# RWKV time mixing with a gated mixture of experts: the token-shift mixture split between ScalarE and VectorE, K projected in float32

## The chip, the core and the metric

The kernel runs on one core of a Trainium2 chip. The metric is the device time of one execution in microseconds. In the profile PE is TensorE, PEld its weight loads, DVE VectorE, ACT ScalarE, POOL GpSimd, SP the queue that issues most DMAs. PSUM has 8 banks here, used as `bank[:, n, :]`, each 128 partitions by 512 float32 columns.

## The reference

4096 tokens (4 sequences of 1024) with 256 channels. `xn` is the layer norm of x. Two branches read it: the time mixing (`s`) and a mixture of 8 experts with top-2 routing and a shared expert (`ffn`); the result is `x + s * silu(ffn)`.

```python
xt = layernorm(xn) * ln_w + ln_b
x_prev = shift of xt by one token, zero at the start of a sequence
K = (xt*mk + x_prev*(1-mk)) @ Wk.T
V = (xt*mv + x_prev*(1-mv)) @ Wv.T
R = sigmoid((xt*mr + x_prev*(1-mr)) @ Wr.T)
S_t = S_(t-1) * sigmoid(time_decay) + K_t        # a scan over the tokens
y = (R * ((S * exp(time_first) + K) * V)) @ Wo.T
s = xn + y
```

The routing takes the sigmoid of 8 logits per token, chooses one of two groups of experts, then the two best experts in it, and divides their scores by their sum. The two rows that a token gets among the experts' outputs are added with these weights.

## The kernel before

Stages, in order of time: both norms' statistics and the shared expert, by groups of 512 tokens (0 to 93 us); the routing on VectorE (93 to 117 us); time mixing over 8 groups of 512 tokens (to 238 us), during which GpSimd scatters the normed rows by expert into `sorted_rows`; 72 tiles of 128 sorted rows through the experts (to about 360 us); the sums, the gate and the output. Each engine has its own program, written out by hand; they meet only in semaphores (`wait_ge`), and each engine works its instructions off in the order written.

Time mixing keeps channels on the partitions: `xt[b]` is [128, 2 halves, 513], column 0 holding the token before the group. Group g uses buffer b = g % 2. For one group:

- ScalarE `set_z` applies the second norm's scale to four row tiles; TensorE `z_transposes` turns them into banks 0 and 1; ScalarE `set_xt` writes `xt` from there.
- GpSimd `difference` computes `diff[b] = xt - x_prev`. For odd groups it first copies the token at the edge from `xt[0]` to `xt[1]`.
- VectorE `mixture` makes `diff * m + x_prev` for K, R and V, in two halves each (L874). `mix_k`, `mix_r` and `mix_v` are one buffer each.
- K is projected by three float32r products: ScalarE `k_hi` rounds `mix_k`, VectorE `k_lo` (L879) takes what the rounding left off, TensorE multiplies high with high, high with low and low with high, 12 matmuls (`project_k`). R and V are projected in float32 (`project`, L1155), 4 matmuls, which the profile shows as 8 records.
- R has two halves that both go through bank 6. ScalarE `gate_r` empties it by a sigmoid between them.
- VectorE `scan` computes S over 512 tokens, then S * first + K into `rwkv`. `finish_rwkv` multiplies by V (L903), by the gate (L909), and makes `mid_lo` (L913) from ScalarE's `mid_hi` (`rwkv_hi`, L531).
- TensorE `y_out` multiplies by Wo, the group before's, between the halves of R. ScalarE `copy_y` takes the result to `y_new`, one buffer for all groups, and GpSimd `add_y` adds `y_new` to the normed rows.

`copy_y` of group g waits until `add_y` of group g-1 has read `y_new`:

```python
if pair == 0 and not first_:
    act.wait_ge(s_set, g)
```

`add_y` of a group also waits for its scatters, since they read the rows that it overwrites. GpSimd's order after the routing is: 8 scatters for each group (4 row tiles by 2 places), with `add_y(g - 2)` and `difference(g + 1)` ahead of group g's. It starts when the places are set (`places_set`).

In the routing VectorE works through small operations, each waiting for the one before (`link`). When `chosen` is known it makes the mixtures of group 0 (`meanwhile`), while TensorE counts the chosen per expert (L1141, L1142), then scans the counts (L694) to the places (L713) and the extra columns of the rows (L716). GpSimd sums the chosen scores beside it (L372 to L385). `route_rest` turns them into weights after group 0's scan.

Of the kernel before, what the change touches and what calls it, by code (L numbers as in the profile page):

```python
# [28 lines left out]
F32R = mybir.dt.float32r  # L29
# [44 lines left out]
def gated_time_mix_kernel(nc, x, vectors, bias, router, wk_wo, wr_wv, expert_w, out):  # L74
# [6 lines left out]
    with ExitStack() as ctx:  # L81
# [3 lines left out]
        def sem(name):  # L85
# [7 lines left out]
        wa_hi = sb("wa_hi", [P, 2, KC, C], F32R)  # L93
        wa_lo = sb("wa_lo", [P, 2, KC, C], F32R)
        wa = sb("wa", [P, 2, KC, C])
# [39 lines left out]
        last_s = sb("last_s", [P, KC])  # L135

# [3 lines left out]
        attn_stage = shared_out[:, shared_end - 2 * KC * C:shared_end].rearrange(  # L140
            "p (w k c) -> p w k c", w=2, k=KC)
# [9 lines left out]
        diff = [scratch[:, at:at + GK], sb("diff_odd", [P, GK])[:]]  # L151
        mix_k = scratch[:, at + GK:at + 2 * GK]
# [5 lines left out]
        mix_r = xring_flat[:, 0:GK]  # L158
        mix_v = xring_flat[:, XRING // 2 * ROW:XRING // 2 * ROW + GK]

        ET = EXPERTS * TILES
        rwkv_parts, y_parts, v_parts = [[a[:, n * ET:(n + 1) * ET] for n in range(4)] for a in (rwkv, y_new, mix_v)]
# [7 lines left out]
        logit_rows = diff[1][0:2 * EXPERTS, 0:GROUP]  # L170
# [11 lines left out]
            (diff[1], wa[:].rearrange("p w k c -> p (w k c)"), tables[:].rearrange("p a n -> p (a n)"))]  # L182
# [39 lines left out]
        table_set, scores_read, column_set = sem("table_set"), sem("scores_read"), sem("column_set")  # L222
        column_turned, weight_at_set, pool_step = sem("column_turned"), sem("weight_at_set"), sem("pool_step")

        z_set, zt_done, xt_set = sem("z_set"), sem("zt_done"), sem("xt_set")
        edge_set, diff_set = sem("edge_set"), sem("diff_set")
        mix_k_set, mix_r_set, mix_v_set = sem("mix_k_set"), sem("mix_r_set"), sem("mix_v_set")
        k_hi_set, k_lo_set, k_done = sem("k_hi_set"), sem("k_lo_set"), sem("k_done")
# [24 lines left out]
        def _(sp):  # L253
# [5 lines left out]
            sp.dma_start(attn_stage, wk_wo).then_inc(attn_in, 16)  # L259
            for e in range(0, EXPERTS, 4):  # L260
                sp.dma_start(stage[:, e:e + 4], expert_w[:, e:e + 4]).then_inc(experts_in, 16)
            sp.dma_start(wa[:], wr_wv).then_inc(wa_in, 16)
# [16 lines left out]
            sp.wait_ge(r_done, 2 * GROUPS)  # L279
            for r in range(XRING // 2):  # L280
                load_sorted(r, r, False)
            sp.wait_ge(v_done, 2 * GROUPS)
# [33 lines left out]
        def _(pool):  # L316
# [22 lines left out]
            nc.gpsimd.tensor_tensor(wa_lo[:], attn_stage, f32(wa_hi[:]), ALU.subtract).then_inc(attn_lo_set, 1)  # L339
# [4 lines left out]

            def difference(g):
                b = g % 2
                pool.wait_ge(xt_set, 2 * g + 2)
                if g >= 2:
                    pool.wait_ge(mix_v_set, 2 * g - 2)
                if b == 1:  # L350

                    nc.gpsimd.tensor_copy(xt[1][:, :, 0:1], xt[0][:, :, GROUP:GROUP + 1]).then_inc(edge_set, 1)
                    pool.wait_ge(edge_set, g // 2 + 1)
                nc.gpsimd.tensor_tensor(diff[b].rearrange("p (k t) -> p k t", k=KC), xt[b][:, :, 1:GROUP + 1],
                                        xt[b][:, :, 0:GROUP], ALU.subtract).then_inc(diff_set, 1)
# [8 lines left out]

            pool.wait_ge(edge_zero, 1)
            difference(0)


            pool.wait_ge(chosen_set, 1)
            product, steps = score_tmp, 0  # L370
            for n, is_one in enumerate((is_first, is_second)):
                ins = nc.gpsimd.tensor_tensor(product, is_one, scores, ALU.mult)  # L372
                for width in (ET // 2, ET // 4, ET // 8):
                    steps += 1
                    ins.then_inc(pool_step, 1)
                    pool.wait_ge(pool_step, steps)
# [953 lines left out]
```

## Time and profile before

| | |
|---|---|
| median of 3 runs | 424.78 us (424.3 to 425.84) |
| the profiled execution | 424.06 us, its span 422.2 us |
| VectorE busy | 335.7 us, 80% |
| TensorE busy | 290.9 us, 69% |
| GpSimd busy | 234.1 us, 55% |
| ScalarE busy | 204.0 us, 48% |
| time mixing over the groups, roughly | 117 to 238 us |

A busy share is an average over the stages. What counts for this change is which engine waits for which in the stretch from 93 to 240 us. A busy VectorE isn't always working: an instruction that waits for a resource of the chip after it was issued counts as busy and shows as a longer duration than its like.

### The profile page before, as it was taken

The numbers are of one execution on the slowest core, as the hardware profiler recorded it, in microseconds if no ns is written. First come the engines' busy times: TensorE is split into PE (matmuls) and PEld (weight loads), VectorE is DVE, ScalarE is ACT, GpSimd is POOL, SyncE is SP. The second block draws the span as 40 slices with busy tenths as digits, with TensorE's granted clock in tenths as the row PEclk, the third lists the DMA queues.
The fourth block names the chain that finished last, engine by engine and source line by source line (L and its number), as shares of the span: only waits on it lengthen the run. The fifth ranks groups of instructions, "written<-read, shape, count | busy, mean of one in ns | idle before, by whom it ended". The sixth has DMA issues, their size and how long they took to land.

```text
span 422.2 us, 6591 instructions
## 1 busy us (share of the span) xinstructions
PE 290.9 (69%) x1667; PEld 229.7 (54%) x1667; DVE 335.7 (80%) x716; ACT 204.0 (48%) x462; POOL 234.1 (55%) x213
## 2 busy tenths in 40 slices
PE   0365799973758887987989699999999996000000
PEld 0244677762526555655655389999999996000000
DVE  3767677769999999999999628887887875299981
ACT  3441667685325435444422256666666664253530
POOL 2112231312768978878788526666666667056761
PEclk9996699995699999999999879999999999555555
DMA  7989970000022121121112416777777662798122
GB/s 256 395 313 268 315 191 1 0 2 0 0 75 76 51 87 52 63 75 63 63 71 74 125 34 166 216 233 218 225 229 222 210 195 99 248 389 309 66 83 99
DMA packets 44142, 61.82 MB, mean 146 GB/s; under 512 B 4557, under 2 KB 35280, under 8 KB 43856
## 3 DMA queue, kind: packets, MB, share of 16 engines
q1 hardware_dynamic: 37152, 44.59, 34.3%
q0 software_dynamic: 6528, 16.86, 10.8%
q8 instruction: 14, 0.23, 0.2%
q14 instruction: 16, 0.13, 0.1%
q10 hardware_dynamic: 432, 0.02, 0.1%
HBM read 30.90 MB, written 31.60 MB: 148 GB/s over the span
## 4 chain that ended last, share of the span: by engine, by line
DVE 40%; PE 40%; issue 8%; ACT 4%; DMA 4%; POOL 1%; DVEq 0%; POOLq 0%; SPq 0%
PE bank L1036 10%; PE bank L1038 9%; PE bank L1037 9%; DVE xring L998 6%; DVE scratch L909 5%; DVE xring L874 4%; PE bank L1260 4%; DVE scratch L923 3%; PE bank L1155 2%; PE bank L1045 2%; DVE scratch L874 2%; DVE mid_lo L913 2%; DVE xring L790 2%; PE bank L1279 2%; DVE stats L750 2%
## 5 line engine op out<-in xcount | busy, mean ns | idle before, releaser
L411 POOL DMA_INDIRECT expert_rows<-scratch,dest x72 | 70.9, 985 | 38.2 <-issue 24.3
L399 POOL DMA_INDIRECT sorted_rows<-rows,place x64 | 71.1, 1110 | 22.0 <-issue 21.1
L1155 PE MATMUL bank<-xring,wa 128*128 128x512 f32 x128 | 61.0, 610 | 8.2 <-DVE xring L874 7.4
L1036 PE MATMUL bank<-wx_hi,in_hi 128*128 x144 | 46.9, 326 | 0.3 <-DVE in_lo L964 0.3
L964 DVE TENSOR_TENSOR in_lo<-bank,in_hi 128x256 fp32r<-128x256 f32 x72 | 30.4, 422 | 14.6 <-ACT in_hi L599 13.0
L1038 PE MATMUL bank<-wx_hi,in_lo 128*128 x144 | 40.7, 282 | 0.0
L1155 PEld LDWEIGHTS bank<-xring,wa 128*128 128x128 f32 x128 | 23.6, 194 | 31.3 <-issue 21.3
L1037 PE MATMUL bank<-wx_lo,in_hi 128*128 x144 | 40.6, 282 | 0.0
L342 POOL TENSOR_TENSOR wx_lo<-scratch,wx_hi x8 | 15.0, 1878 | 45.3 <-ACT wx_hi L466 45.3
L1036 PE MATMUL bank<-wx_hi,mid_hi 128*128 (+1 forms) x104 | 36.4, 350 | 1.7 <-DVE mid_lo L810 1.5
L599 ACT CAST in_hi<-bank 128x256 fp32r<-128x256 f32 x72 | 27.1, 376 | 13.1 <-PE bank L1260 13.1
L970 DVE TENSOR_TENSOR scratch<-bank,scratch 128x128 f32<-128x128 f32 x72 | 21.0, 291 | 13.8 <-ACT scratch L604 6.9
L604 ACT ACTIVATE scratch<-bank 128x128 f32<-128x128 f32 x72 | 20.0, 278 | 24.0 <-PE bank L1038 24.0
L1260 PE MATMUL bank<-ident,xring 128*128 128x128 f32 x144 | 28.2, 278 | 3.8 <-DMA xring<-sorted_rows 2.8
L1038 PE MATMUL bank<-wx_hi,mid_lo 128*128 (+1 forms) x104 | 30.3, 291 | 0.0
L1037 PE MATMUL bank<-wx_lo,mid_hi 128*128 (+1 forms) x104 | 30.0, 289 | 0.0
L1036 PE MATMUL bank<-wa_hi,mid_hi 128*128 128x256 f32 x64 | 22.7, 355 | 10.0 <-DVE mid_lo L913 10.0
L1036 PEld LDWEIGHTS bank<-wx_hi,in_hi 128*128 128x128 f32 x144 | 27.1, 188 | 1.7 <-issue 0.7
L1037 PEld LDWEIGHTS bank<-wx_lo,in_hi 128*128 128x128 f32 x144 | 27.3, 190 | 0.1
L1038 PEld LDWEIGHTS bank<-wx_hi,in_lo 128*128 128x128 f32 x144 | 27.1, 188 | 0.0
L1045 PE MATMUL bank<-ident,xring 128*128 128x128 f32 x64 | 11.2, 333 | 22.6 <-DVE xring L790 22.6
L909 DVE TENSOR_TENSOR scratch<-scratch 128x512 f32<-128x512 f32 x16 | 24.6, 1577 | 0.0
(184 smaller groups left out, 901.3 us busy)
## 6 DMA issues: line engine op xcount, KB each, us to landing
sorted_rows<-pad_row SPq DMA_DIRECT2D x1, 9288.0 KB, 34.7
xring<-sorted_rows SPq DMA_DIRECT2D x72, 129.0 KB, 2.2
rows<-x SPq DMA_DIRECT2D x4, 1024.0 KB, 10.2
wx_hi<-expert_rows SPq DMA_DIRECT2D x4, 1024.0 KB, 12.1
wx_lo<-expert_rows SPq DMA_DIRECT2D x4, 1024.0 KB, 13.4
scratch<-expert_w SPq DMA_DIRECT2D x2, 1536.0 KB, 12.4
scratch<-x SPq DMA_DIRECT2D x5, 512.0 KB
out<-scratch SPq DMA_DIRECT2D x5, 512.0 KB, 2.9
```

Of the source, the lines that this page charges most:

```text
L399: nc.gpsimd.indirect_dma_start(sorted_rows, bass.IndirectOffsetOnAxis(ap=place[:, t:t + 1], axis=0), rows[:, t, :], None).then_inc(scatter ...
L411: nc.gpsimd.indirect_dma_start(expert_rows, bass.IndirectOffsetOnAxis(ap=dest[:, r:r + 1], axis=0), yring[:, r % YRING, :], None, bounds_c ...
L599: nc.scalar.copy(in_hi[:, u % 2, 0:C], bank[:, u % 2, 0:C]).then_inc(e_hi_set, 1)
L874: nc.vector.scalar_tensor_tensor(to[:, cols], diff[b][:, cols], vec[:, which, k:k + 1], xt[b][:, k, 0:GROUP], ALU.mult, ALU.add).then_inc( ...
L909: nc.vector.tensor_tensor(rwkv[:, cols], rwkv[:, cols], r_gate[:, cols], ALU.mult).then_inc(rwkv_set, 1)
L964: nc.vector.tensor_tensor(in_lo[:, u % 2, 0:C], bank[:, u % 2, 0:C], f32(in_hi[:, u % 2, 0:C]), ALU.subtract).then_inc(e_lo_set, 1)
L998: nc.vector.scalar_tensor_tensor(acc[b][:, t, :], y_slots[b][:, n, t, C:2 * C], weight2[:, g * GT + t:g * GT + t + 1], acc[b][:, t, :], AL ...
L1036: nc.tensor.matmul(out_ap, hi_l, hi_r, start=first_, stop=False)
L1037: nc.tensor.matmul(out_ap, hi_l, lo_r, start=False, stop=False)
L1038: return nc.tensor.matmul(out_ap, lo_l, hi_r, start=False, stop=last_)
L1155: mm = nc.tensor.matmul(bank[:, bank_no, :], wa[:, w, k, d * P:(d + 1) * P], mixed[:, k * GROUP:(k + 1) * GROUP], start=k == 0, stop=k == ...
L1260: mm = nc.tensor.transpose(bank[:, u % 2, k * P:(k + 1) * P], xring[:, slot, k * P:(k + 1) * P], ident[:])
```

## The change

The mixture `xt*m + x_prev*(1-m)` is made in two parts. ScalarE multiplies `xt` by m into the mixture's buffer (`part`), VectorE adds `x_prev * (1 - m)` (`mixture`, with `rest` = 1 - m). GpSimd's difference, ScalarE's `k_hi` and VectorE's `k_lo` go; K is projected in float32 like R and V. ScalarE copies the edge token (`set_edge`). `mix_r` and `mix_v` have two buffers, `mix_k` one. GpSimd's `add_y` comes four groups behind the scatters instead of two (`ADD_LAG`). The sum of the chosen scores moves from GpSimd to `route_rest` on VectorE. The three mixtures of group 0 are made ahead of the picks, and TensorE counts the chosen behind K and R of group 0. VectorE alternates the products by V and by the gate, and finishes group g before the V mixture of group g+1. The loops are written out. The weights of K come with those of R and V in one transfer; the first four sorted tiles are loaded after R of group 6, the next after V of group 6.

```diff
+ADD_LAG = 4
...
             for g in range(GROUPS):
 
-                if g >= 2:
-                    add_y(g - 2)
-                if 1 <= g < GROUPS - 1:
-                    difference(g + 1)
+                if g >= ADD_LAG:
+                    add_y(g - ADD_LAG)
...
-            for g in range(GROUPS - 2, GROUPS):
+            for g in range(GROUPS - ADD_LAG, GROUPS):
                 add_y(g)
...
+            def part(to, done, which, g):
+
+                for k in range(KC):
+                    act.wait_ge(xt_set, 2 * g + k + 1)
+                    nc.scalar.mul(to[:, k * GROUP:(k + 1) * GROUP], xt[g % 2][:, k, 1:GROUP + 1],
+                                  vec[:, which, k:k + 1]).then_inc(done, 1)
+
+            def part_k(g):
+                if g >= 1:
+                    act.wait_ge(k_done, g)
+                part(mix_k[g % 2], k_part_set, mk, g)
...
-            def mix_group(g, b, before_=True, before2=True, after1=True, after2=True):
-
-                if after1 and before_:
-                    act.wait_ge(mix_v_set, 2 * g)
-                    set_xt(g + 1, 1 - b)
+            def mix_group(g):
+                before_, after1 = g >= 1, g + 1 < GROUPS
                 if before_:
                     rwkv_hi(g - 1)
-                if after2:
+                if after1:
+                    if before_:
+                        act.wait_ge(mix_v_set, 2 * g)
+                    set_xt(g + 1, (g + 1) % 2)
+                    if g % 2 == 0:
+                        set_edge(g + 1)
+                if g + 2 < GROUPS:
                     set_z(g + 2)
+                if after1:
+                    part_k(g + 1)
                 gate_r(g, 0)
+                if after1:
+                    part_r(g + 1)
                 if before_:
-                    copy_y(g - 1, 0, not before2)
+                    copy_y(g - 1, 0, g == 1)
                 gate_r(g, 1)
                 if after1:
-                    act.wait_ge(k_done, g + 1)
-                    k_hi(g + 1)
+                    part_v(g + 1)
                 if before_:
-                    copy_y(g - 1, 1, not before2)
+                    copy_y(g - 1, 1, g == 1)
...
-            def mixture(to, done, which, g, b):
-
+            def mixture(to, done, part_set, which, g):
+
+                if g % 2 == 1:
+                    dve.wait_ge(edge_set, g // 2 + 1)
                 for k in range(KC):
+                    dve.wait_ge(part_set, 2 * g + k + 1)
                     cols = slice(k * GROUP, (k + 1) * GROUP)
-                    nc.vector.scalar_tensor_tensor(to[:, cols], diff[b][:, cols], vec[:, which, k:k + 1],
-                                                   xt[b][:, k, 0:GROUP], ALU.mult, ALU.add).then_inc(done, 1)
...
+                    nc.vector.scalar_tensor_tensor(to[g % 2][:, cols], xt[g % 2][:, k, 0:GROUP], rest[:, which, k:k + 1],
+                                                   to[g % 2][:, cols], ALU.mult, ALU.add).then_inc(done, 1)
...
+            for g in range(GROUPS):
+                if g >= 1:
+                    mixture(mix_v, mix_v_set, v_part_set, mv, g)
+                scan(g, g % 2, g >= 1)
+                if g + 1 < GROUPS:
+                    mixture(mix_k, mix_k_set, k_part_set, mk, g + 1)
+                    mixture(mix_r, mix_r_set, r_part_set, mr, g + 1)
+                if g == 0:
+                    route_rest(dve, link)
+                finish_rwkv(g)
```

GpSimd's queue, from the places on, before. L399 is a scatter, L361 `add_y`, L354 `difference`, L352 the edge copy; the first eight scatters are those of group 0:

```order
L352 COPY scratch<-scratch 128x2
L354 TENSOR_TENSOR diff_odd<-scratch 128x1024
L399 DMA sorted_rows<-rows,place 9216x258 x8
L354 TENSOR_TENSOR scratch<-scratch 128x1024
L399 DMA sorted_rows<-rows,place 9216x258 x8
L361 TENSOR_TENSOR rows<-scratch,rows 128x4x256
L352 COPY scratch<-scratch 128x2
L354 TENSOR_TENSOR diff_odd<-scratch 128x1024
L399 DMA sorted_rows<-rows,place 9216x258 x8
```

The same queue in the changed kernel, where L367 is the scatter and L354 `add_y`:

```order
L367 DMA sorted_rows<-rows,place 9216x258 x32
L354 TENSOR_TENSOR rows<-scratch,rows 128x4x256
L367 DMA sorted_rows<-rows,place 9216x258 x8
L354 TENSOR_TENSOR rows<-scratch,rows 128x4x256
L367 DMA sorted_rows<-rows,place 9216x258 x8
```

The first addition stood behind 16 scatters and now stands behind 32; the differences are gone.

TensorE's order around the routing, before. L1134 are the transposes of group 0 and then of group 1, L1141 and L1142 the counts, the next rows K of group 0 (the first three of twelve matmuls):

```order
L1134 MATMUL bank<-ident,scratch 128x128 x8
L1141 MATMUL bank<-xring,before 128x256
L1142 MATMUL bank<-xring,ones 128x256
L1134 MATMUL bank<-ident,scratch 128x128 x8
L1036 MATMUL bank<-in_hi,wa_hi 128x512
L1037 MATMUL bank<-in_lo,wa_hi 128x512
L1038 MATMUL bank<-in_hi,wa_lo 128x512
```

In the changed kernel, where L1124 are both groups' transposes, the L1138 rows K, R and V of group 0, L1132 and L1133 the counts:

```order
L1124 MATMUL bank<-ident,scratch 128x128 x16
L1138 MATMUL bank<-scratch,wa 128x512 x4
L1138 MATMUL bank<-xring,wa 128x512 x4
L1132 MATMUL bank<-odd_mix_v,before 128x256
L1133 MATMUL bank<-odd_mix_v,ones 128x256
L1138 MATMUL bank<-xring,wa 128x512 x4
L1187 MATMUL bank<-ident,scratch 1x128
```

The counts moved behind the transposes of group 1, K and R. On VectorE the changed order of the same part, from the choice of a group of experts (L670) over the mixtures (L877) to the first pick:

```order
L670 TENSOR_TENSOR scratch<-scratch 128x128 x2
L877 SCALAR_TENSOR_TENSOR scratch<-scratch,rest 128x512 x2
L877 SCALAR_TENSOR_TENSOR xring<-scratch,rest,xring 128x512 x4
L678 TENSOR_REDUCE scratch<-scratch 128x32
L679 TENSOR_TENSOR tables<-scratch 128x256
```

Before, the mixtures of group 0 (four instructions, K and R) came behind all picks; now six come ahead of them.

## Rows read from the trace of the kernel before

**Rows 1.** Busy time by stretch: start and end, length, then each engine's (instructions), clock, DMA.
```profile
93.00:117.00 24.00, 13.83 (x47) 10.24 (x48) 22.18 (x53) 10.87 (x21) 10.32 (x13) 0.57 0.00 1
...
133.00:240.00 107.00, 92.35 (x388) 58.38 (x386) 101.84 (x119) 43.15 (x75) 88.32 (x70) 0.98 0.19 69
```

**Rows 2.** TensorE in order of time: start, duration, engine, line, tiles, [idle before].
```profile
158.16 1.04 PE L1134 MATMUL bank<-ident,scratch 128*128 128x128 f32 x8
158.95 0.48 PE L1036 MATMUL bank<-in_hi,wa_hi 128*128 128x512 f32 x1
...
161.82 1.88 PE L1155 MATMUL bank<-xring,wa 128*128 128x512 f32 x4
165.94 0.36 PE L1036 MATMUL bank<-wa_hi,mid_hi 128*128 128x256 f32 x1 [2.24 <-DVE mid_lo L913]
...
174.93 1.04 PE L1134 MATMUL bank<-ident,scratch 128*128 128x128 f32 x8
...
234.32 3.70 PE L1155 MATMUL bank<-xring,wa 128*128 128x512 f32 x8 [0.58 <-DVE xring L874]
...
241.86 0.55 PE L1036 MATMUL bank<-wa_hi,mid_hi 128*128 128x256 f32 x1 [0.30 <-DVE mid_lo L913]
```

**Rows 3.** VectorE in order of time, the pair of gate products L909, twice.
```profile
159.47 4.95 DVE L909 TENSOR_TENSOR scratch<-scratch 128x512 f32<-128x512 f32 x2
...
238.74 1.60 DVE L909 TENSOR_TENSOR scratch<-scratch 128x512 f32<-128x512 f32 x2
```

**Rows 4.** GpSimd in order of time: scatters, a difference (L354), an addition (L361).
```profile
117.66 1.20 POOL L399 DMA_INDIRECT sorted_rows<-rows,place  x1 [3.83 <-issue]
119.17 0.96 POOL L399 DMA_INDIRECT sorted_rows<-rows,place  x1 [0.30 <-issue]
...
128.75 1.89 POOL L354 TENSOR_TENSOR scratch<-scratch 128x1024 f32<-128x1024 f32 x1 [0.38 <-ACT scratch L521]
...
140.57 2.15 POOL L399 DMA_INDIRECT sorted_rows<-rows,place  x1 [0.30 <-issue]
...
159.21 2.20 POOL L361 TENSOR_TENSOR rows<-scratch,rows 128x1024 f32<-128x1024 f32 x1
```

**Rows 5.** VectorE in order of time in the routing, and the scan of group 0.
```profile
97.21 0.59 DVE L682 TENSOR_REDUCE scratch<-scratch 128x32 f32<-128x256 f32 x1
...
102.48 1.58 DVE L686 TENSOR_TENSOR scratch<-tables,scratch 128x256 f32<-128x256 f32 x1
104.10 0.42 DVE L689 TENSOR_TENSOR xring<-scratch 128x256 bf16<-128x256 f32 x1
...
109.03 0.67 DVE L694 TENSOR_TENSOR_SCAN xring<-tables,bank 128x256 f32<-128x256 f32 x1
...
112.03 2.09 DVE L709 TENSOR_TENSOR xring<-xring,scratch 128x256 f32<-128x256 f32 x1
...
116.59 0.19 DVE L716 TENSOR_SCALAR rows<-my_place 128x32 f32<-128x32 f32 x1
...
117.20 2.32 DVE L923 TENSOR_TENSOR_SCAN scratch<-decay,bank 128x512 f32<-128x512 f32 x2
```

**Rows 6.** ScalarE and TensorE in the routing, in order of time; last a stretch's busy times.
```profile
100.29 1.45 ACT L521 ACTIVATE scratch<-bank,vec 128x512 f32<-128x512 f32 x2 [2.06 <-PE bank L1134]
...
101.63 1.69 ACT L516 ACTIVATE scratch<-rows,rstd 128x256 f32<-128x256 f32 x4
...
104.98 1.91 PE L1134 MATMUL bank<-ident,scratch 128*128 128x128 f32 x8
...
109.25 0.76 PE L1036 MATMUL bank<-in_hi,wa_hi 128*128 128x512 f32 x1 [2.36 <-DVE in_lo L879]
...
116.88 1.96 PE L1155 MATMUL bank<-xring,wa 128*128 128x512 f32 x4 [0.78 <-ACT scratch L535]
...
105.00:113.60 8.60, 6.24 (x19) 4.96 (x19) 8.28 (x16) 3.98 (x7) 7.80 (x12) 0.50 0.00 0
```

**Rows 7.** ScalarE in order of time, a pair of casts of 512 columns.
```profile
145.56 1.22 ACT L531 CAST mid_hi<-scratch 128x512 fp32r<-128x512 f32 x2 [1.34 <-DVE scratch L909]
```

More of the change, by code:

```diff
@@ L1137, in _, with count_chosen @@
             z_transposes(0)
-            pe.wait_ge(chosen_set, 1)
-            nc.tensor.matmul(bank[:, 7, 0:ET], before[:], chosen, start=True, stop=True)
-            nc.tensor.matmul(bank[:, 7, ET:2 * ET], ones[:], chosen, start=True, stop=True).then_inc(counted, 1)
-            def project_k(d):
-                for k in range(KC):
-                    cols = slice(d * P, (d + 1) * P)
-                    tok = slice(k * GROUP, (k + 1) * GROUP)
-                    mm = product(bank[:, 2 + d, :], wa_hi[:, 0, k, cols], wa_lo[:, 0, k, cols],
-                                 in_hi[:, 0, tok], in_lo[:, 0, tok], k == 0, k == KC - 1)
-                return mm
+            def count_chosen():
+                pe.wait_ge(chosen_set, 1)
+                nc.tensor.matmul(bank[:, 7, 0:ET], before[:], chosen, start=True, stop=True)
+                nc.tensor.matmul(bank[:, 7, ET:2 * ET], ones[:], chosen, start=True, stop=True).then_inc(counted, 1)
             def project(w, d, bank_no, mixed):
@@ L1194, in mix_group @@
                 if not before_:
[L1196 to L1198 removed]
+                    count_chosen()
                 pe.wait_ge(mix_v_set, 2 * g + 2)
@@ L1202, in mix_group @@
                 for d in range(KC):
-                    project(1, d, 4 + d, mix_v).then_inc(v_done, 1)
+                    project(1, d, 4 + d, mix_v[g % 2]).then_inc(v_done, 1)
+                if not before_:
+                    pe.wait_ge(column_set, 1)
+                    nc.tensor.transpose(bank[0:1, 7, 0:P], small[:, COLUMN:COLUMN + 1],
+                                        ident[:]).then_inc(column_turned, 1)
             pe.wait_ge(attn_lo_set, 1)
@@ L1208, in _ @@
             pe.wait_ge(down_free, GROUPS + 1)
-            mix_group(0, 0, before_=False, before2=False)
-            mix_group(1, 1, before2=False)
-            with pe.Fori(0, (GROUPS - 4) // 2) as k:
-                mix_group(2 * k + 2, 0)
-                mix_group(2 * k + 3, 1)
-            mix_group(GROUPS - 2, 0)
-            mix_group(GROUPS - 1, 1, after1=False)
+            for g in range(GROUPS):
+                mix_group(g)
             pe.wait_ge(y_copied, 2 * GROUPS - 2)
```

176 lines of the change are left out of this document (67 added, 109 removed).

## The prediction, made before the changed kernel ran

> **What bounds the kernel now.** I read the stretches first, then the order of time of the time-mixing part, then who waits for whom, last GpSimd's queue. In the loop over the groups, 133 to 240 us, VectorE is busy 101.8 of 107.0 us and TensorE 92.4 [rows 1]: look there for which engine the other waits for. One group, from its transposes at 158.16 to the next group's at 174.93, takes 16.8 us. TensorE stands still in it twice: 2.24 us for VectorE's `mid_lo`, and for a mixture ahead of V, which cost 0.58 ahead of V of group 7 [rows 2]. Its own work is then 16.8 - 2.2 - 0.6 - 0.2 (hand-overs, my estimate) = 13.8 us. VectorE is the bound, and part of its time is no work: the pair of products in L909 takes 1.60 us at the loop's end, but 4.95 us from 159.47 on [rows 3], where GpSimd runs an addition from 159.21 [rows 4] and a difference behind it. In the routing ahead of the loop (93 to 117 us) VectorE is busy 22.2 of 24.0 us, TensorE 13.8 at a clock of 0.57 [rows 1]. GpSimd scatters from 117.66 on; nothing waits for the scatters before the loop ends.
>
> I name TensorE's pieces T (transposes), K, R, V (projections) and y (output product); R has two halves with bank 6 emptied between them.
>
> **Part 1, the routing.** The picks run from 97.21 to 104.52 [rows 5]. The change puts six mixture instructions ahead of them, and each needs ScalarE's part first. ScalarE writes `xt` of group 0 until 101.74 [rows 6]; six parts at 0.61, the mean of a pair of 512-column casts in 1.22 [rows 7], end at 105.4, the last mixture at 106.1. So VectorE stands still for some 5 us from 97.2. The picks cost 7.3 less 1.16, because one of them took 1.58 instead of 0.42 beside GpSimd's difference [rows 5], which is gone: 6.15. `chosen` is ready at 112.3, against 104.5 before.
>
> Now the counts. Before, they stand ahead of T of group 1. Now they stand behind K and both halves of R. `z` of group 1 comes after the six parts: 105.4 + 1.7 [rows 6] = 107.1. T takes 1.95 at the low clock, to 109.1. K is now 4 float32 matmuls, 8 records like V, which takes 3.70 with a modelled end [rows 2], so 3.45 until the next piece can start: 0.43 a record at full clock and 0.86 at half. In the profile T took 1.91 after an idle stretch, and the granted clock is 0.50 from 105 to 113.6, that is through T and most of K [rows 6]. TensorE is without work until T now too; T and K then follow each other without a gap, so I give T and a third of K the low level: K ends at 113.8 (2.8 records at 0.86, the rest at 0.43). With all of K low it is 116.0, with T and K at full clock 111.4. The first half of R (half of V's 3.45) ends at 115.5, the gate costs 0.78 [rows 6], the second half ends at 118.0, counts 0.6: 118.6. VectorE waits 6.3 us for them.
>
> From the scan of the counts to the places took 109.03 to 116.78 = 7.75; 1.66 of it was an addition of 0.43 that took 2.09 beside a difference [rows 5]; now 6.1. Places at 124.8, first scatter 0.9 later [rows 4, 5], 125.7 instead of 117.66: **+8.0**. The scan of group 0, at 117.20 before, is late by as much.
>
> **Part 2, the additions four groups late.** `y_new` is one buffer. ScalarE's copy of group 1's y waits for group 0's addition (`s_set`). That addition stood behind 16 scatters on GpSimd's queue; it now stands behind 32. Eight scatters take 117.66 to 128.75 = 11.1, or 1.39 each; undisturbed ones follow each other in 0.96 + 0.30 = 1.27 [rows 4]. I take 1.36, nearer the mean, since VectorE idles more than before in this stretch: 43.5, until 169.2. The addition is 2.2 [rows 4]: 171.4. Behind the waiting copy on ScalarE's queue are the second gate of group 2, the V part of group 3, the other copy; T of group 4 waits for that copy: 0.6 + 0.6 + 1.2 + 0.6 = 3.0. T of group 4 starts at 174.5 instead of 158.16: **+16.3**.
>
> Would it be that late anyway? Without the wait it would come at 158.2 + 8.0 + 2.6 (the chosen scores, now on VectorE: twice a 0.42 product and a 0.59 reduction, two small ones) - 2 x 1.6 (two groups at the new pace) = 165.6. So some 9 us of TensorE's idle time are the new wait.
>
> One scatter at 140.57 took 2.15 [rows 4]. The Trainium skill ("SBUF — State Buffer", section "SBUF: two separate sides") says that GpSimd can't write descriptors while VectorE runs an operation that takes both ports. By that rule a waiting VectorE would leave the scatters at their undisturbed pace, and the sum would be 2.9 us lower, 431. The trace before agrees in kind only, its 0.96 beside longer ones.
>
> **Part 3, the five groups left.** GpSimd's difference is gone, and so are VectorE's stalls behind it and the split of K. VectorE no longer decides; TensorE does: 13.8 plus K's 3.45 instead of 2.87 (158.95 to 161.82, [rows 2]) = 14.4 a group. ScalarE gains six parts of 0.61 and loses one cast. After the second product's cast it has `xt`, `z`, the K part and a gate, 5.1 us, before R's second half may start; TensorE fills these with T, K, R and half of y. By these durations only some 0.2 us cover it. I take 14.4; 13.6 for the last group, which has no T. After 9 us without work I take the clock at its low level, as in the routing after TensorE's idle there: T costs 1.9 instead of 0.8 and the first records of K 1.1 more, together 2.2. Together 2.2 + 4 x 14.4 + 13.6 = 73.4, V of group 7 ends at 247.9. Before, the same span was 158.16 to 238.0 = 79.8: **-6.4**. Next additions come every 8 x 1.39 + 2.2 = 13.3 us, faster than the groups, so they don't bind again.
>
> **Part 4, the hand-over to the experts.** The last product started 3.85 after V [rows 2]. Products and gates now alternate, so one half's gate product (0.8, half of a pair) no longer lies behind V's end, where ScalarE's cast of the other half covered part of it before; I take half: **-0.4**. Sorted rows are loaded a group earlier, scatters end near 220, so neither is waited for. The experts and the last stage are unchanged. The weight transfers before the routing move the same bytes; I put them at nothing, covered by the shared expert.
>
> **Sum.** 8.0 is inside 16.3. 16.3 - 6.4 - 0.4 = +9.5. The profiled execution took 424.06 us for a span of 422.2; 433.6. The median of the runs shown is 424.78, 0.7 higher; I say 434.0. Bounds: scatters 1.27 to 1.50 each, -2.9 to +4.5; counts with T and K at full clock, -2.4, or at half throughout, +2.2; a group 14.2 to 15.4 (ScalarE's chain instead of TensorE), -1 to +5; clock after the wait from no loss to twice the loss, -2.2 to +2.2.
>
> **Rivals.**
> - *The wait binds but costs little.* Clock up early, scatters at 1.27, no clock loss: 434.0 - 2.9 - 2.4 - 2.2 = 426.5, with 14.2 a group 425.7. For it: VectorE has less work, the undisturbed rows are many. Against: all must hold at once.
> - *Faster: the wait isn't on the path.* If the addition came before ScalarE wants to copy, T of group 4 starts at 165.6, then 71.2 without clock loss, end -1.4, hand-over -0.4: 422.3; with a routing less late by the 2.4 above 419.9. The mechanism is TensorE's pace of 14.4 instead of 16; it decides only if GpSimd has the addition done by about 160, hence a first scatter at 114 or a scatter in 1.0 us. Against: 32 scatters at the shortest pace are 40.6 us.
> - *More slower: additions fall on VectorE's path.* L909 shows that a product with both operands in SBUF waits for GpSimd's addition. Three more additions within the loop, 2.2 each, on products whose cast ScalarE needs for the next gate, of which only 0.2 is covered: up to +6.6, 440.6. For it: the 4.95 at L909. Against: by the times above the additions fall mostly into the scan, while VectorE has 2 us of idle. The Trainium skill ("SBUF — State Buffer", "Summary: rules for kernel authors") gives the rule: with two SBUF inputs on VectorE and a GpSimd operation that reads SBUF, the second one waits to the end of the first. That would hit the mixtures too, +2.2 each time.
>
> **How the numbers follow.** Forecast 0.70 (own range 429 to 438.5); costs little 0.12; faster 0.08; more slower 0.10. What a measurement can tell from no change is about 0.5%, 422.7 to 426.9. Faster by more: the third case's 0.08, less a bit, 0.07. Same: 0.07, from the little-cost case for the most part. Slower 0.86. The range 427.5 to 439.5 leaves out the faster case, half of the low one and part of the highest.
>
> **What would show it.** VectorE idle from 97 to 102 and from 112 to 118 waiting for TensorE; places at 124.8; 32 scatters in a row, then the addition near 169; ScalarE's copy L536 waiting some 12 us for GpSimd; T of group 4 near 174.5; then groups of 14.4 us with TensorE never waiting over 0.3 us; V of group 7 near 248. I am wrong if the copy doesn't wait for `s_set`, if groups 3 to 7 take 16 us, or if the loop ends before 240.

## The result and the profile after

The changed kernel takes **429.66 us** (median of 4 runs, 428.77 to 430.61) against 424.54 us of the kernel before beside it: ratio 1.0104, interval 1.0080 to 1.0127. A second, larger set of runs gave 428.9 against 425.06 us, ratio 1.0092 (1.0078 to 1.0106). The forecast was 434.0 us, +9.5 us. The sign and the path of the loss were right; its size was not: +6.0 us between the two profiled executions (430.07 against 424.06 us), and +5.1 and +3.8 us between the medians, where +9.5 had been said.

TensorE in the order of time, from V of group 2 on (start us, duration us, engine, line, operation, operands, count, and in brackets the idle time ahead with its releaser). L1124 is T, L1138 K, R and V, L1026 the first of y's products:

```profile
159.64 3.60 PE L1138 MATMUL bank<-xring,wa 128*128 128x512 f32 x8
172.78 1.97 PE L1124 MATMUL bank<-ident,scratch 128*128 128x128 f32 x8 [9.54 <-ACT scratch L536]
189.78 1.04 PE L1124 MATMUL bank<-ident,scratch 128*128 128x128 f32 x8
203.80 1.04 PE L1124 MATMUL bank<-ident,scratch 128*128 128x128 f32 x8
217.82 1.04 PE L1124 MATMUL bank<-ident,scratch 128*128 128x128 f32 x8
226.12 1.95 PE L1138 MATMUL bank<-xring,wa 128*128 128x512 f32 x4 [0.68 <-ACT scratch L529]
242.48 3.60 PE L1138 MATMUL bank<-odd_mix_v,wa 128*128 128x512 f32 x8
249.12 0.36 PE L1026 MATMUL bank<-wo_hi,mid_hi 128*128 128x256 f32 x1 [2.82 <-DVE mid_lo L912]
```

T of group 4 starts at 172.78 us, against 158.16 [rows 2], after 9.54 us without work, and what it waits for is ScalarE's copy to `y_new` (L536). From there on groups are 14.02 us apart (189.78, 203.80, 217.82), where one took 16.8 before. The stretch 133 to 240 us shows who works in it now (length, busy time and instructions of PE, PEld, DVE, ACT, POOL, granted clock, DMA share, GB/s):

```profile
133.00:240.00 107.00, 93.42 (x351) 53.72 (x350) 87.53 (x118) 60.33 (x111) 73.92 (x64) 0.95 0.24 83
```

VectorE, the bound before, is down from 101.8 to 87.5 us [rows 1]; TensorE still has only 93.4 of 107.0, and 9.5 of what is left is the wait. What led to the wait, engine by engine, first VectorE and TensorE in the routing, then GpSimd's first scatter and first addition and ScalarE's copies:

```profile
102.46 1.41 DVE L877 SCALAR_TENSOR_TENSOR scratch<-scratch,rest 128x512 f32<-128x512 f32 x2 [5.30 <-ACT scratch L501]
112.18 0.42 DVE L685 TENSOR_TENSOR odd_mix_v<-scratch 128x256 bf16<-128x256 f32 x1
107.11 1.94 PE L1124 MATMUL bank<-ident,scratch 128*128 128x128 f32 x8 [6.89 <-ACT scratch L484]
113.08 1.88 PE L1138 MATMUL bank<-xring,wa 128*128 128x512 f32 x4
117.53 0.27 PE L1132 MATMUL bank<-odd_mix_v,before 128*128 128x256 bf16 x1
117.95 0.69 DVE L689 TENSOR_TENSOR_SCAN odd_mix_v<-tables,bank 128x256 f32<-128x256 f32 x1 [5.35 <-PE bank L1133]
124.73 1.15 POOL L367 DMA_INDIRECT sorted_rows<-rows,place  x1 [32.39 <-DVE rows L711]
167.67 2.19 POOL L354 TENSOR_TENSOR rows<-scratch,rows 128x1024 f32<-128x1024 f32 x1
169.95 0.58 ACT L536 COPY scratch<-bank 128x512 f32<-128x512 f32 x1 [12.61 <-POOL rows L354]
172.14 0.58 ACT L536 COPY scratch<-bank 128x512 f32<-128x512 f32 x1
```

VectorE stands still 5.30 us for ScalarE's parts, then 5.35 us for the counts, which TensorE has behind R of group 0. The first scatter is at 124.73 us, 32 of them end at 167.67 us (1.342 us each), the addition ends at 169.86 us, and ScalarE's copy, for which ScalarE had stood still 12.61 us, runs at once.

### The profile page after: what moved, and what is told of

It reads as the page before. It is cut to its first block, busy times and chain, and to the rows that moved or that the text cites. A ratio compares the mean times of both kernels' runs of the same rounds, so it can differ in the third digit from the quotient of the medians.

```text
span 428.3 us, 6475 instructions
## 1 busy us (share of the span) xinstructions
PE 295.2 (69%) x1635; PEld 224.5 (52%) x1635; DVE 316.1 (74%) x715; ACT 223.9 (52%) x506; POOL 204.5 (48%) x191
## 4 chain that ended last, share of the span: by engine, by line
PE 51%; DVE 21%; POOL 9%; ACT 6%; issue 5%; DMA 4%; POOLq 0%; DVEq 0%; SPq 0%; ACTq 0%
PE bank L1138 11%; PE bank L1026 10%; PE bank L1028 9%; PE bank L1027 9%; POOL sorted_rows L367 8%; DVE xring L988 5%; PE bank L1240 4%; PE bank L1035 2%; DVE xring L790 2%; PE bank L1259 2%; DVE stats L750 2%; DMA wx_lo<-expert_rows 2%; PE bank L1124 2%; DVE xring L996 2%; DVE rows L1003 1%
## 5 line engine op out<-in xcount | busy, mean ns | idle before, releaser
L367 POOL DMA_INDIRECT sorted_rows<-rows,place x64 | 67.2, 1050 | 51.0 <-DVE rows L711 32.4
L1138 PE MATMUL bank<-scratch,wa 128*128 128x512 f32 x96 | 48.6, 653 | 5.4 <-DVE scratch L877 3.1
L1026 PE MATMUL bank<-wx_hi,in_hi 128*128 x144 | 47.0, 326 | 0.1
L1026 PE MATMUL bank<-wx_hi,mid_hi 128*128 (+1 forms) x104 | 36.4, 350 | 1.7 <-DVE mid_lo L810 1.5
L1138 PEld LDWEIGHTS bank<-scratch,wa 128*128 128x128 f32 x96 | 19.6, 214 | 26.9 <-issue 23.4
L354 POOL TENSOR_TENSOR rows<-scratch,rows 128x1024 f32<-128x1024 f32 x8 | 17.6, 2194 | 28.4 <-ACT scratch L536 28.3
L960 DVE TENSOR_TENSOR scratch<-bank,scratch 128x128 f32<-128x128 f32 x72 | 21.0, 291 | 13.6 <-ACT scratch L599 6.9
L1138 PE MATMUL bank<-xring,wa 128*128 128x512 f32 x64 | 29.6, 594 | 1.5 <-ACT scratch L529 1.5
L525 ACT CAST mid_hi<-scratch 128x512 fp32r<-128x512 f32 x16 | 9.8, 620 | 36.5 <-DVE scratch L908 36.5
L1240 PE MATMUL bank<-ident,xring 128*128 128x128 f32 x144 | 28.1, 277 | 0.7
L1026 PEld LDWEIGHTS bank<-wx_hi,in_hi 128*128 128x128 f32 x144 | 27.3, 189 | 1.5 <-issue 0.5
```

The lines of the kernel that those rows point to most:

```text
L367: nc.gpsimd.indirect_dma_start(sorted_rows, bass.IndirectOffsetOnAxis(ap=place[:, t:t + 1], axis=0), rows[:, t, :], None).then_inc(scatter ...
L960: nc.vector.tensor_tensor(h_t[:, (u - 1) % 2, :], bank[:, 2 + (u - 1) % 2, INNER:2 * INNER], silu_t[:, (u - 1) % 2, :], ALU.mult).then_inc ...
L1026: nc.tensor.matmul(out_ap, hi_l, hi_r, start=first_, stop=False)
L1138: mm = nc.tensor.matmul(bank[:, bank_no, :], wa[:, w, k, d * P:(d + 1) * P], mixed[:, k * GROUP:(k + 1) * GROUP], start=k == 0, stop=k == ...
L1240: mm = nc.tensor.transpose(bank[:, u % 2, k * P:(k + 1) * P], xring[:, slot, k * P:(k + 1) * P], ident[:])
```

## The experiments

Each stands beside the kernel before on the same chip. The theory (A): the late addition makes TensorE wait at T of group 4, and that wait, with the low clock behind it, is all of the loss and more. The rivals: TensorE or VectorE hold the groups anyway; the additions cost as much elsewhere. "Group 4 takes 14.02 us" means from T of group 4 to T of group 5.

### The lag alone: two groups, three groups

```diff
-ADD_LAG = 4
+ADD_LAG = 2
```

> The changed kernel with the addition two groups behind the scatters instead of four. Theory A (the new wait of TensorE at the transposes of group 4, for a y_new that the late addition has not let go, is the loss): the wait of 9.5 us at 172.8 us goes, the transposes of group 4 start where V of group 2 ends, at about 163.1 us, and the 2.1 us that the low clock behind the wait costs go with it: 430.1 - 9.7 - 2.1 = 418.3 us in a profiled execution, ratio to the kernel before 0.985. Rival B (the groups are held by VectorE or by TensorE's own work, and the wait only stands in front of that): 428 to 431 us, ratio 1.01. Rival C (the earlier additions land on VectorE's mixtures in groups 1 and 2 and cost as much as the wait): 423 to 427 us.

Measured: **416.05 us** against 425.37, ratio 0.9778 (0.9738 to 0.9818). TensorE's transposes, and below them the stretch 142 to 205 us:

```profile
148.22 1.04 PE L1124 MATMUL bank<-ident,scratch 128*128 128x128 f32 x8
162.26 1.04 PE L1124 MATMUL bank<-ident,scratch 128*128 128x128 f32 x8
176.28 1.04 PE L1124 MATMUL bank<-ident,scratch 128*128 128x128 f32 x8
```

```profile
142.00:205.00 63.00, 63.00 (x255) 37.09 (x254) 55.43 (x77) 43.23 (x82) 47.97 (x41) 1.00 0.21 75
```

No wait is left: TensorE is busy 63.00 of 63.00 us at full clock, and group 4 takes 14.02 us where it took 17.00 behind the wait. Theory A holds, B and C fall. At T of group 5 the gain is 189.78 - 176.28 = 13.5 us. Of these 3.0 us are the clock behind the wait (I had expected 2.1), 9.7 are the wait (from T of group 3 to T of group 4 took 23.74 us and now takes 14.04), and 0.8 us this execution was ahead already at T of group 3 (148.22 against 149.04 us), since its first transposes took 1.09 instead of 1.97 us, which the edit doesn't touch. The profiled executions are 14.4 us apart; the other 0.9 us are in group 6, where the changed kernel lost them behind an addition. So the profiled time, 415.69 us, is 2.6 us below what theory A gave.

```diff
-ADD_LAG = 4
+ADD_LAG = 3
```

> The changed kernel with the addition three groups behind the scatters. Theory A: 24 scatters at 1.34 us from 124.7 us end at 156.9 us, the addition at 159.1 us and the two copies behind it before 163.1 us, so TensorE waits little or not at all, and the time is that of the lag of two within 1 us, 418 to 420 us. If each group of lag is worth 8 scatters wherever it stands (rival B), the time is half way, 424 us.

Measured: 417.08 us, ratio 0.9800 (0.9761 to 0.9839). The addition starts at 156.55 us and ends at 158.75. ScalarE's copy, and T of group 4:

```profile
158.84 0.59 ACT L536 COPY scratch<-bank 128x512 f32<-128x512 f32 x1 [1.76 <-POOL rows L354]
162.80 1.04 PE L1124 MATMUL bank<-ident,scratch 128*128 128x128 f32 x8
```

ScalarE already waits 1.76 us for the addition here, but its second copy ends at 161.61 us, 1.2 us before T of group 4 needs the bank, so TensorE doesn't wait. The lag has a threshold, and it lies at the point at which TensorE needs the bank, a little behind the one at which ScalarE wants to copy: three groups still fit ahead of it, four don't. A price by the group of lag is refuted.

### The chain ahead of the wait, shortened

```diff
                 mm.then_inc(k_done, 1)
+                if not before_:
+                    count_chosen()
                 for d in range(KC):
                     pe.wait_ge(mix_r_set, 2 * g + 2)
...
-                if not before_:
-                    count_chosen()
```

> The changed kernel (addition four groups behind) with the two counts of the chosen experts right behind K of group 0 on TensorE instead of behind R. Theory A (the chain to the wait is counts, places, 32 scatters, addition, copies): the counts run at 113.2 instead of 117.6 us, the first scatter comes at 120.3 instead of 124.7 us, the transposes of group 4 at 168.4 instead of 172.8 us, and the end 4.4 us earlier: 425.7 us in a profiled execution, ratio 1.002. Rival B (the end is held by something else): no change, 429 to 431 us.

Measured: 424.48 us (10 runs), ratio 0.9975 (0.9958 to 0.9993), that is 1.2 points below the changed kernel's. GpSimd's first scatter and TensorE's transposes of groups 4 and 5:

```profile
120.47 1.15 POOL L367 DMA_INDIRECT sorted_rows<-rows,place  x1 [27.98 <-DVE rows L711]
168.79 1.97 PE L1124 MATMUL bank<-ident,scratch 128*128 128x128 f32 x8 [8.29 <-ACT scratch L536]
184.39 1.04 PE L1124 MATMUL bank<-ident,scratch 128*128 128x128 f32 x8
```

The first scatter is 4.3 us earlier and T of group 4 is 4.0 us earlier, as theory A says. Group 4 takes 15.60 instead of 17.00 us; that is the rest, and it is not the edit's doing: the unaltered kernel shows 15.43 us in another execution (below).

```diff
-            meanwhile()
             dve.wait_ge(table_set, EXPERTS + 2)
...
             nc.vector.tensor_tensor(chosen, is_first, is_second, ALU.add).then_inc(chosen_set, 1)
 
+            meanwhile()
             dve.wait_ge(counted, 1)
...
-                if not before_:
-                    count_chosen()
...
             pe.wait_ge(down_free, GROUPS + 1)
+            count_chosen()
             for g in range(GROUPS):
                 mix_group(g)
```

> The changed kernel (addition four groups behind) with group 0's mixtures on VectorE behind the choice of the experts instead of ahead of it, and the counts on TensorE between the transposes of groups 0 and 1. Theory A: the experts are chosen at 103.3 instead of 112.6 us, the counts run in TensorE's idle time, the mixtures end at 107.4 us before K of group 0 can start, the places are there at about 113.5 instead of 123.9 us and the first scatter at 114.3 us; the transposes of group 4 come 10.4 us earlier, at 162.4 us, and the low clock behind the wait mostly goes: 418 to 420 us, ratio 0.987. Rival B (end held by something else): 429 to 431 us. Rival D (the mixtures now make K late): K of group 0 starts past 110 us and the gain is 2 to 4 us smaller.

Measured: 419.35 us, ratio 0.9847 (0.9812 to 0.9882). First scatter at 114.74 us, 10.0 earlier; T of group 4 at 163.12 us, 9.7 earlier; K of group 0 starts at 109.48 us, so the later mixtures don't make it late (rival D). The time is as expected. One part is not: TensorE still waits 7.03 us (its group 3 came earlier too), and group 4 takes 17.08 us, so the 3 us of low clock stayed.

### Both edits, and one more

> Both edits of the runs before it: the addition two groups behind, and group 0's mixtures on VectorE behind the choice, with the counts between the transposes of groups 0 and 1. Theory A (TensorE's own work holds the groups once no wait for y_new is left): the transposes of group 3 start at about 141.9 us as with the second edit alone, those of group 4 one undisturbed group of 14.03 us later, at 155.9 instead of 162.3 us with the first edit alone, so the time is 416.05 - 6.3 = 409.7 us. Rival B (GpSimd's 64 scatters, which start 10 us earlier, or the experts' start behind the last of them hold the end): no better than 413 us.

Measured: **407.21 us** against 425.06, ratio 0.9586 (0.9572 to 0.9601). It beats the kernel before by 4.1% and the changed one by some 5%. It is better than expected because T of group 3 starts at 138.25 us, not at 141.9: this execution was 2.0 us ahead at T of group 1 already (105.76 against 107.75 us), and TensorE kept its full clock from 112 us on, where the run before it had 0.94 from 127.7 to 136 us and 0.79 from 136 to 142. From there the groups are 14.02 us apart, and no T waits.

```diff
+            act.wait_ge(zt_done, 1)
+            set_z(1)
             part_k(0)
             part_r(0)
             part_v(0)
-            act.wait_ge(zt_done, 1)
-            set_z(1)
```

> As the run before it, with ScalarE making z of group 1 ahead of its parts of group 0's mixtures. ScalarE's table of rows has set z(1) at 105.9 to 107.6 us behind six parts of 3.9 us; ahead of them it ends at 103.9 us, the transposes of group 1 run at 104.1 us, and K of group 0 then waits for VectorE's first mixture, at about 106.8 instead of 109.5 us. Theory A: 2.7 us less, 407 us. Rival: the later parts make the mixtures end at 108.5 instead of 107.8 us and the places later, and R or the counts take back more than 1 us of it: 408 to 410 us.

Measured: 408.51 us, ratio 0.9620 (0.9603 to 0.9638): no gain, rather a small loss. The rival's time is right; what takes the gain back shows further on, at group 0's output product. TensorE at y of group 0 and at the second half of R of group 1, first in the run before, then here:

```profile
127.68 0.36 PE L1026 MATMUL bank<-wo_hi,mid_hi 128*128 128x256 f32 x1 [1.62 <-DVE mid_lo L912]
131.60 1.96 PE L1138 MATMUL bank<-scratch,wa 128*128 128x512 f32 x4 [2.26 <-ACT scratch L529]
```

```profile
127.70 0.55 PE L1026 MATMUL bank<-wo_hi,mid_hi 128*128 128x256 f32 x1 [3.43 <-DVE mid_lo L912]
131.62 3.75 PE L1138 MATMUL bank<-scratch,wa 128*128 128x512 f32 x4 [1.02 <-ACT scratch L529]
```

T of group 2 starts 2.5 us earlier (117.33 against 119.87 us), but y of group 0 starts at the same moment, since VectorE (routing, scan, products) has the path there. The lead became idle time, 3.43 instead of 1.62 us, and behind it the granted clock is 0.50 from 127.7 to 136 us, against 1.00. T of group 3 starts 2.7 us later (140.94 against 138.25 us), although group 1 started earlier. These are one execution each; since the clock behind a wait differs between executions of one kernel (below), that the longer wait lowered the clock is what the two rows suggest, not shown.

### What an addition costs where it stands beside VectorE

The changed kernel has additions within the last groups that fall on VectorE's operations between two SBUF operands (VectorE's rows, then GpSimd's):

```profile
192.75 3.69 DVE L877 SCALAR_TENSOR_TENSOR xring<-scratch,rest,xring 128x512 f32<-128x512 f32 x2
205.54 3.68 DVE L912 TENSOR_TENSOR mid_lo<-scratch,mid_hi 128x512 fp32r<-128x512 f32 x2
219.19 2.97 DVE L908 TENSOR_TENSOR scratch<-scratch 128x512 f32<-128x512 f32 x1
193.68 2.20 POOL L354 TENSOR_TENSOR rows<-scratch,rows 128x1024 f32<-128x1024 f32 x1
206.48 2.18 POOL L354 TENSOR_TENSOR rows<-scratch,rows 128x1024 f32<-128x1024 f32 x1
219.42 2.19 POOL L354 TENSOR_TENSOR rows<-scratch,rows 128x1024 f32<-128x1024 f32 x1
```

A pair of mixtures takes 3.69 us where one undisturbed takes 1.41, a product 2.97 where 0.69 is usual: the addition's length more each time. TensorE waited 0.68 us for it, once, at 226.12 us. Three runs ask how much such a stall is worth, all with the addition two groups behind.

```diff
...
+                twice = y_new.rearrange("p (t c) -> p t c", t=GT)
+                nc.gpsimd.tensor_tensor(twice, twice, row, ALU.add).then_inc(again_set, 1)
+                pool.wait_ge(again_set, g + 1)
                 nc.gpsimd.tensor_tensor(row, y_new.rearrange("p (t c) -> p t c", t=GT), row,
```

> The changed kernel with the addition two groups behind and GpSimd's operation in it done twice (y_new plus the row into y_new first, so the output holds the row twice). It measures what an addition costs where it falls on VectorE's operations. Theory A (VectorE's operations between SBUF and SBUF wait while GpSimd's addition runs, but TensorE's own 14.03 us a group hide it): within 1.5 us of the kernel with one addition, 416 to 417.5 us, with eight more VectorE operations of 2 us over their usual duration. Rival (such a stall reaches TensorE, as the forecast's case of the additions on VectorE's path had it): each of eight stalls costs 0.7 to 2.2 us, 422 to 433 us. GpSimd's own row, eight scatters of 1.34 and two operations of 2.2 us, is 15.1 us a group against 14.03, and its lag takes that up over eight groups (8.7 us).

Measured: **427.53 us**, ratio 1.0054 (1.0029 to 1.0079): some 11.5 us over the kernel with one addition at the same lag. My expectation fell. TensorE, VectorE's products by the gate, GpSimd:

```profile
157.82 1.96 PE L1141 MATMUL bank<-xring,wa 128*128 128x512 f32 x4 [1.04 <-ACT scratch L532]
164.47 1.04 PE L1127 MATMUL bank<-ident,scratch 128*128 128x128 f32 x8
179.81 1.04 PE L1127 MATMUL bank<-ident,scratch 128*128 128x128 f32 x8
163.75 1.38 DVE L911 TENSOR_TENSOR scratch<-scratch 128x512 f32<-128x512 f32 x1
165.76 1.96 DVE L911 TENSOR_TENSOR scratch<-scratch 128x512 f32<-128x512 f32 x1
162.38 2.19 POOL L355 TENSOR_TENSOR scratch<-scratch,rows 128x1024 f32<-128x1024 f32 x1
164.65 2.52 POOL L357 TENSOR_TENSOR rows<-scratch,rows 128x1024 f32<-128x1024 f32 x1
```

Groups are 15.3 to 15.7 us apart. Both products are stalled, the second to 1.96 us; behind it come ScalarE's rounding, then in its order the gate, then the second half of R, which waits 1.04 to 1.43 us in each of four groups. That is the path that the forecast's third rival named. It is not all of the 11.5 us. At the end of V of group 7 this kernel is 7.8 us behind the one with a single addition (239.5 against 231.7 us), and 0.9 of that it was behind at T of group 3 already: 6.9 us are the groups. At the first expert product it is 11.6 us behind (250.88 against 239.30 us). GpSimd's longer queue ends its scatters later, and TensorE waits for the first sorted rows, 4.13 us against 0.99:

```profile
243.63 0.69 PE L1243 MATMUL bank<-ident,xring 128*128 128x128 f32 x2 [4.13 <-DMA xring<-sorted_rows]
```

GpSimd's own group is as long as TensorE's, 162.38 - 146.97 = 15.4 us, so the next run moves the second operation, in place on the row, four scatters away from the product:

```diff
+                    if g >= ADD_LAG and t == g * GT + 2:
+                        old = rows[:, (g - ADD_LAG) * GT:(g - ADD_LAG + 1) * GT, 0:C]
+                        pool.wait_ge(s_set, g - ADD_LAG + 1)
+                        nc.gpsimd.tensor_tensor(old, old, old, ALU.add).then_inc(again_set, 1)
```

> As the run with GpSimd's operation twice (addition two groups behind), with the second operation four scatters, 5.4 us, behind the first instead of right behind it, for the six groups whose addition stands between scatters; it doubles the row in place, so the output differs. GpSimd has the same work, eight scatters of 1.34 and two operations of 2.2 us, 15.1 to 15.4 us a group. Theory S (in the run before it the 15.4 us a group came from the second operation standing on VectorE's second product, behind which ScalarE's rounding and gate and then TensorE's R waited 1.0 to 1.4 us): the operation now stands beside VectorE's scan and last step, which read a bank of PSUM, the pace goes back to 14.03 us in the first groups, and the time is 416 to 421 us. Theory P (GpSimd's own pace of 15.4 us a group held TensorE): no change, 426 to 429 us.

Measured: 420.02 us, ratio 0.9897 (0.9872 to 0.9922), within theory S's range and outside P's. The group from T of group 3 to T of group 4 is 14.03 us long again (148.15 to 162.18), the later ones are not. T of groups 4 to 6, TensorE's wait for sorted rows, and the additions:

```profile
162.18 1.04 PE L1131 MATMUL bank<-ident,scratch 128*128 128x128 f32 x8
176.64 1.04 PE L1131 MATMUL bank<-ident,scratch 128*128 128x128 f32 x8
191.29 1.04 PE L1131 MATMUL bank<-ident,scratch 128*128 128x128 f32 x8
236.94 0.69 PE L1247 MATMUL bank<-ident,xring 128*128 128x128 f32 x2 [3.86 <-DMA xring<-sorted_rows]
160.47 2.20 POOL L354 TENSOR_TENSOR rows<-scratch,rows 128x1024 f32<-128x1024 f32 x1
175.03 2.19 POOL L354 TENSOR_TENSOR rows<-scratch,rows 128x1024 f32<-128x1024 f32 x1
189.60 2.19 POOL L354 TENSOR_TENSOR rows<-scratch,rows 128x1024 f32<-128x1024 f32 x1
```

TensorE's groups are 14.46 and 14.65 us apart, GpSimd's 14.56 and 14.57. GpSimd needs less here than I had put down (14.56, not 15.1: its in-place operation takes 1.9 us). In both runs the two engines settle at one pace, GpSimd's. `y_new` doesn't hold TensorE (ScalarE's copies never wait for GpSimd here, and TensorE's only waits in groups 4 to 6 are for the gate); the tie that the rows show is the product, which takes 1.77 to 1.87 us here as soon as GpSimd's group is longer than TensorE's. So S and P are both half right: the stall carries the delay, GpSimd's pace sets its size. That the addition could not drift past the product is my reading; no run separates it. Of the 3.8 us that this execution is behind the kernel with one addition, the groups hold only 1.4; 2.1 come between V of group 7 and the first expert product, with the wait for sorted rows, which neither theory had.

```diff
-                nc.gpsimd.tensor_tensor(row, y_new.rearrange("p (t c) -> p t c", t=GT), row,
+                nc.gpsimd.tensor_tensor(row[:, 0, 0:8], y_new[:, 0:8], row[:, 0, 0:8],
```

> The changed kernel with the addition two groups behind and cut to 8 columns of one tile (its output leaves out nearly all of the addition), so that GpSimd hardly holds up VectorE in the groups. Theory A (one addition a group hides in TensorE's own work, which is busy all the time from 142 to 205 us): 415 to 416.5 us, the time with the whole addition, 416.05 us, and no product of VectorE of 1.23 us any more. Rival: the stalls cost 0.5 us in each of eight groups, 412 us.

Measured: 416.45 us, ratio 0.9794 (0.9768 to 0.9821), the same as with the whole addition. All products by the gate now take 0.69 us, and T is 14.02 us apart as before. One whole addition a group costs nothing at this lag: TensorE has 14.02 us of its own work, GpSimd 13.0, after which it waits 1.0 us for ScalarE's copy. With the short addition GpSimd waits 2.8 us instead.

### The changed kernel once more

> The changed kernel unaltered, in more rounds, to settle how much slower it is than the kernel before: the budget of the two profiled executions gives 6.0 us, the first medians 5.1 us. Expected ratio 1.010 to 1.014, and in the trace the transposes of group 4 at 172 to 173.5 us.

Measured: 428.9 us, ratio 1.0092 (1.0078 to 1.0106). T of group 4 is at 172.73 us behind a wait of 9.56 us, within 0.05 us of the first execution. What differs is the clock behind the wait. The stretches 172.8 to 177 and 177 to 182 us, first of the first execution, then of this one (the column before the last two is the clock):

```profile
172.80:177.00 4.20, 4.20 (x11) 2.75 (x12) 2.62 (x4) 3.12 (x7) 3.15 (x3) 0.50 0.27 96
177.00:182.00 5.00, 5.00 (x12) 2.23 (x11) 1.67 (x2) 2.24 (x6) 4.34 (x4) 0.83 0.29 106
```

```profile
172.80:177.00 4.20, 4.20 (x13) 2.88 (x14) 2.62 (x4) 3.12 (x7) 3.17 (x4) 0.68 0.27 96
177.00:182.00 5.00, 5.00 (x21) 2.94 (x20) 3.25 (x3) 3.81 (x8) 4.38 (x4) 1.00 0.29 106
```

Group 4 takes 15.43 us here, 17.00 there. The same wait costs 1.4 or 3.0 us of low clock, by the execution.

## Why the prediction was half right

What the first profiled executions give for each term of the sum:

| Term | forecast | measured |
|---|---|---|
| T of group 4 late | +16.3 | +14.6 (172.78 - 158.16) |
| from there to the end of V of group 7 | -6.4 | -6.6 (73.3 us against 79.9) |
| from there to the first expert product | -0.4 | -1.7 (7.5 us against 9.2) |
| the rest | 0 | -0.4 |
| sum (unrounded) | +9.5 | +6.0 |

**Right: the mechanism and its path.** The late routing, 32 scatters in a row, the addition near 169 us (167.67), a copy that waits 12.61 us ("some 12"), T of group 4, then groups that TensorE bounds. The lag experiments show that this is the whole loss: without the wait the same kernel is 2.2% faster than before. What that gain consists of (GpSimd's difference gone, ScalarE's parts, K in float32) no run takes apart.

**The step that failed, Part 2 with Part 1: the size of +16.3.** It was 1.7 us too large, added up from small errors, all on one side. K of group 0 ended at 113.08, not 113.8 us: the granted clock was 0.69 from 107 to 112.5 us, where T and a third of K at the low level, as in the forecast, work out at 0.60. From the counts to the places took 5.9, not 6.1 us; in all the first scatter came 1.0 us earlier than said (124.73, not 125.7). The scatters took 1.342 us each, not 1.36, which is 0.6 us over 32, and the rest of the chain 2.92 instead of 3.1. The two that had bounds (the scatters 1.27 to 1.50 us, K's end 111.4 to 116.0) lie well inside them.

**The second, Part 4: the hand-over was put at -0.4 and gave -1.7.** VectorE's share is -0.8: y of group 7 starts 3.04 us behind V's end (246.08 to 249.12) where it took 3.85 before [rows 2]. The other -0.9 came with the clock: from y to the first expert product took 4.49 us (249.12 to 253.61), 5.35 before (241.86 to 247.21). TensorE's products ran at full clock until 250.4 us here, and in the kernel before at the low level from the start (the third product of y, first before, then after):

```profile
242.43 0.41 PE L1038 MATMUL bank<-wa_hi,mid_lo 128*128 128x256 f32 x1
249.43 0.27 PE L1028 MATMUL bank<-wo_hi,mid_lo 128*128 128x256 f32 x1
```

The forecast had no term for the clock of that place.

**Part 3 came out by luck: its errors cancel.** A group takes 14.02 us, not 14.4: the pieces follow each other without any gap, and K's growth of 0.58 us was added to a rest of 13.8 that held 0.4 us too much. That is 1.5 us over four groups, and the last one took 13.2 us, not 13.6. Against that, group 4 lost 3.0 us to the clock where 2.2 was said, and group 6 lost 0.9 in all behind an addition, for which the sum had nothing. The sum fits; its terms don't.

**The natural start of group 4 was said to be 165.6 us; it is 162.3 to 163.1.** So the wait was a little longer than the 9 us of the forecast, 9.5 to 9.7 us, and 12.7 with the clock behind it. That did not enter the sum, but it is part of why the faster rival's price (419.9 to 422.3 us) was too timid: the kernel without the wait takes 416.05 us. (That price also holds a slip of 0.2 us: 165.6 + 71.2 is 236.8, which is 1.2 and not 1.4 us ahead of 238.0.)

**The rivals.** "Costs little" wanted everything at its fast end and did not happen. "Faster" did not happen in the changed kernel, for the reason given, and names what an earlier addition brings. Of "more slower" the mechanism exists: additions stall mixtures and products by their full length, as the Trainium skill says ("SBUF — State Buffer", "Summary: rules for kernel authors": of a GpSimd operation and a VectorE one with two SBUF inputs the second waits for the first to end); the trace agrees, 1.41 to 3.69 us. Its price did not come, 0.9 us in place of up to 6.6, as TensorE had its own work; with double the work on GpSimd it came, 6.9 us in the groups. On the scatters the Trainium skill ("SBUF — State Buffer", section "SBUF: two separate sides") has GpSimd kept from writing descriptors while VectorE runs an operation that takes both ports. The case built on it, a waiting VectorE and scatters at 1.27 us, did not come, and no run here puts it to the test: VectorE was busy 31.1 of the first 33.6 us of the scatters, at 1.345 us each, and 4.0 of the last 9.3 us, at 1.331 us each.

The net is a difference of two large terms: +14.6, missed by 1.7 us, and -8.6, missed by 1.8 us. Errors of an eighth and a fifth, both on the same side, made 9.5 out of 6.0. The difference between the medians' +5.1 and +3.8 is in part the clock again: in the second profiled execution group 4 is 1.6 us shorter.

## What to carry to other kernels

A buffer that two engines hand over has a date by which it must be free; a lag in the queue ahead of it costs nothing up to that date (two and three groups: 416 and 417 us) and beyond it makes the reader wait (four: 429 us). Work out the date from the engine that bounds the stage before lengthening a queue: with a lag of three ScalarE waited 1.76 us and TensorE not at all. Small work that starts a long serial chain, here two count products of 0.27 us ahead of 32 scatters, goes ahead of every large piece that can wait: in the kernel with the late addition that alone was worth some 5 us, of which 4.0 show in the start of group 4, and with the mixtures behind the picks 10 us.

An engine off the critical path can have more than one way back onto it, and the total hides which: GpSimd's doubled work cost 6.9 us in the groups and 3.8 us at the hand-over to the experts, where TensorE waited for sorted rows.

When a forecast is the difference of two large terms, give the difference the errors of both.

## What the runs showed of the hardware

- The same idle stretch of 9.5 us on TensorE was followed by a low clock that cost 1.4 us in one execution and 3.0 us in another; one stretch of 3.43 us was followed by 8 us at 0.50, one of 1.62 us by none.
- VectorE's operations with both operands in SBUF, the one with a scalar and two SBUF operands among them, stand still while a GpSimd addition runs (a pair 1.41 to 3.69 us, one 0.69 to 2.97), while a scan that reads PSUM keeps its duration: 2.45 us at 180.33 us beside the addition at 180.54 us, as without one. As soon as GpSimd's group was longer than TensorE's (15.4 or 14.56 against 14.03 us), TensorE ran at GpSimd's pace, without a semaphore between them for which it waited.
